# A graph network on one core: VectorE's order, TensorE's turn and the place of the mix inside a triple of tiles

### What is the reference?

```python
for l in range(5):
    edge_fea = concatenate([edge_attr[:, 3:] @ ew1[l], edge_attr[:, 0:3] @ ew2[l]], axis=-1)
    msg = norm[:, None] * (h[row] + edge_fea)
    agg = segment_sum(msg, col, num_segments=n)
    h = relu(concatenate([h, agg], axis=1) @ mlp_w[l] + mlp_b[l])
    h = (h - h.mean(0)) * rsqrt(h.var(0) + EPS) * bn_g[l] + bn_b[l]     # relu too, but for the last layer
```

### What does the change do?

VectorE builds the one-hot matrices of the next triple's first group at the end of a triple, ahead of the take of the second tile (`open_tile`). In the next triple it takes the dense tile ahead of the shared group's matrices. TensorE turns that tile ahead of the shared group; it was turned behind it. The first half of the mix moves from step 7 to step 4 of the dense part 0, the second from step 10 of part 0 to step 24, the start of part 2. A layer's last two stores (4 tiles and 1 tile) become one of 5. The least count of a triple's first groups is 2 where it was 1.

```diff
-                link(dve.tensor_scalar(n_1, n_1, -1.0, 1.0, ALU.add, ALU.max))
+                link(dve.tensor_scalar(n_1, n_1, -1.0, 2.0, ALU.add, ALU.max))
...
-                    for i in range(NB):
-                        nt = min(BT, NT - i * BT)
+                    for i in range(NB - 1):
+                        nt = BT if i < NB - 2 else BT + 1
...
+                    def open_tile(i):
+
+                        dve.reg_mov(n_a, start_h(i, 0))
+                        ones(neg_base[:, ds(i * 3, 1)])
+
                     def triple(i, head):
-                        n = start_h(i, 0)
-                        with dve.Fori(0, n):
+                        with dve.Fori(1, dve.snap(n_a, min_val=2, max_val=MAXG)):
                             ones(neg_base[:, ds(i * 3, 1)])
+                        if not head:
+                            take(i * 3 - 1, 5)
                         ones(neg_base[:, ds(i * 3, 1)], base_b[:, ds(i, 1)])
                         if not head:
-                            take(i * 3 - 1, 5)
                             place(i * 3 - 1, 2)
...
                         if not head:
                             stats_h(i - 1, 3 * P, 3)
+                        open_tile(i + 1)
                         take(i * 3 + 1, 1)
                         place(i * 3 + 1, 1)
...
                     def partly_dense():
+                        open_tile(0)
                         triple(0, True)
                         with dve.Fori(1, NTR) as i:
                             triple(i, False)
-                        n = start_h(NTR, 0)
-                        ones(neg_base[:, NT - 1:NT])
                         take(NT - 2, 5)
                         place(NT - 2, 2)
-                        with dve.Fori(0, n):
+                        with dve.Fori(0, dve.snap(n_a, min_val=2, max_val=MAXG)):
                             ones(neg_base[:, NT - 1:NT])
...
                         if head:
                             made()
+                        else:
+                            turn(i * 3 - 1)
...
-                        dense_sums(i, 0, () if head else {0: lambda: turn(i * 3 - 1), 7: lambda: mix_h(i * 3 - 3, 3, 0),
-                                                          10: lambda: mix_h(i * 3 - 3, 3, 1)})
+                        dense_sums(i, 0, () if head else {4: lambda: mix_h(i * 3 - 3, 3, 0)})
...
-                        dense_sums(i, 2)
+                        dense_sums(i, 2, () if head else {24: lambda: mix_h(i * 3 - 3, 3, 1)})
```

More of the change, by code:

```diff
@@ L78, in build @@
     assert NT % 3 == 1 and NTR % 4 == 0 and WIN_MAX > 0
-    assert KD == 2 and NC + K * (MINS + GG + 1) < COLS and REST > 0 and L >= 3
+    assert KD == 2 and NC + K * (MINS + GG + 2) < COLS and REST > 0 and L >= 3
     assert (NT - 1) % 4 == 0 and NT * X <= 512
@@ L1047, in layer @@
                         for s in range(4):
-                            pool.wait_ge(rows_stored[s], l * (32 * (NB // 4 + (s == 0))))
+                            pool.wait_ge(rows_stored[s], l * (32 * (NB // 4)))
                         gated(pool)
@@ L1210, in _ @@
                 col = counter(dve, "dve_column")
+                n_a = counter(dve, "dve_open")
                 CHAIN = 4
```

### Where does the old version spend its time?

How to read it: one execution, slowest core, us unless ns; L and a number is a source line. 1 busy time by engine, 2 the same in 40 slices (tenths; PEclk the granted TensorE clock), 3 DMA queues, 4 the chain that set the end, 5 groups by cost and what they waited for, 6 DMA issues and landing times. The chain is left out here.

```text
span 6349.7 us, 117441 instructions
## 1 busy us (share of the span) xinstructions
PE 4815.8 (76%) x25939; PEld 3073.1 (48%) x26234; DVE 2355.1 (37%) x7290; ACT 903.7 (14%) x2478; POOL 3667.9 (58%) x3615
## 2 busy tenths in 40 slices
PE   1402478888688887688885888868888777999998
PEld 0201344444344444344443444434444466888887
DVE  5834744444533334333334333343333531001012
ACT  1610000000200002000002000020000232222222
POOL 2888866666477775677766777757777333000014
PEclk9985588888699998799996999979999898999999
DMA  6373365555466665666655666656666541111113
GB/s 227 0 73 10 33 169 164 164 164 163 141 185 183 193 186 160 183 185 193 186 175 171 189 189 186 193 156 192 187 193 183 161 155 54 60 50 59 50 52 94
DMA packets 461894, 906.96 MB, mean 143 GB/s; under 512 B 157569, under 2 KB 284318, under 8 KB 449262
## 3 DMA queue, kind: packets, MB, share of 16 engines
q0 software_dynamic: 250192, 627.20, 36.9%
q1 hardware_dynamic: 157758, 147.03, 7.7%
q10 hardware_dynamic: 53856, 131.73, 6.2%
HBM read 779.74 MB, written 125.94 MB: 143 GB/s over the span
## 5 line engine op out<-in xcount | busy, mean ns | idle before, releaser
L1056 POOL DMA_INDIRECT sets<-rows,index x2960 | 2800.8, 946 | 1139.9 <-issue 875.3
L1505 PE MATMUL bank<-sets,row_out 128*128 x3206 | 1221.4, 413 | 501.8 <-SPq L1008 358.9
L1554 PE MATMUL bank<-resid,arena 128*128 128x512 bf16 x3700 | 1240.5, 380 | 0.0
L1556 PE MATMUL bank<-sets,arena 128*128 128x256 bf16 x3920 | 1069.6, 273 | 19.5 <-issue 11.9
L1506 PE MATMUL bank<-sets,row_out 128*128 x3280 | 964.1, 294 | 133.5 <-SPq L1008 107.9
L1237 DVE TENSOR_SCALAR row_out<-arena,neg_base 128x128 bf16 x2640 | 728.2, 339 | 629.1 <-issue 499.2
L1505 PEld LDWEIGHTS bank<-sets,row_out 128*128 x3280 | 339.4, 103 | 1058.2 <-issue 826.0
L2032 PE MATMUL bank<-sets,arena 128*128 128x256 f32 x2480 | 643.6, 387 | 18.5 <-ACT arena L2048 14.3
L376 POOL DMA_INDIRECT dense<-one,sets x320 | 541.1, 1691 | 199.5 <-issue 96.6
L1554 PEld LDWEIGHTS bank<-resid,arena 128*128 128x128 bf16 x3920 | 384.0, 98 | 513.9 <-issue 103.6
L1085 ACT ACTIVATE index<-arena x740 | 152.2, 206 | 3229.3 <-PE bank L1506 2198.0
(11 more groups left out here) (334 smaller groups left out, 4482.4 us busy)
## 6 DMA issues: line engine op xcount, KB each, us to landing
arena<-dense ACTq DMA_DIRECT2D x80, 1184.0 KB
sets<-rows,index POOLq DMA_INDIRECT x2960
arena<-dense ACTq DMA_DIRECT2D x81, 384.0 KB
rows<-resid SPq DMA_DIRECT2D x60, 512.0 KB, 3.0
expert_out<-arena SPq DMA_DIRECT2D x109, 256.0 KB, 2.9
dense<-feat_t SPq DMA_DIRECT2D x16, 1568.2 KB, 46.6
rows<-sets SPq DMA_DIRECT2D x60, 256.0 KB, 3.4
arena<-expert_in SPq DMA_DIRECT2D x54, 256.0 KB, 2.7
```

Source lines behind the costliest of these rows:

```text
L1056: pool.indirect_dma_start(got0_words[:, j, 0:W0 // 2] if first else got[:, j, :], None, rows0 if first else rows, bass.IndirectOffsetOnAxi ...
L1505: pe.matmul(to, ones, rows_here[:, ds(from_here + j * wide, 2 * D)], start=start, stop=False)
L1554: pe.matmul(bank[:, 5, 0:2 * D], dense_in_sb[:, u * P:(u + 1) * P], high_parts[:, u, :], start=u == 0, stop=False)
L1556: mm = pe.matmul(bank[:, 5, D:2 * D], dense_in_sb[:, u * P:(u + 1) * P], low_parts[:, u, :], start=False, stop=u == NT - 1)
```

### What were the times without the change?

| what | value |
|---|---|
| time, median of 3 runs | 6341.66 us (6332.02 to 6348.94) |
| profiled execution, its own time | 6351.39 us |
| its span | 6349.7 us |
| TensorE matmul busy | 4815.8 us, 76% |
| GpSimd busy | 3667.9 us, 58% |
| VectorE busy | 2355.1 us, 37% |
| gathers of the layers, L1056 | 2960, 946 ns each; idle ahead of them 1139.9 us |
| first layer, place (L1218) to the same place of the next triple | 1150.49 to 1204.07 us, 53.6 us |

### What happened to the run time?

New time over old: 1.0956, so slower.

The changed kernel takes 6948.36 us (median of 8 runs, 6943.34 to 6951.84) against 6342.44 us before in the same comparison (8 runs): ratio 1.0956, 95% interval 1.0944 to 1.0968. It is 606 us slower.

A forecast was written before the change was run, and what follows sets the result against it. The prediction took the five graph layers as deciding, with GpSimd's gathers setting the pace in later ones. Its terms, -32 + 14 - 6 = -24 us, took 6342 to about 6318 us, range 6270 to 6375.

The forecast's parts named there:

- gathers bound a later layer: Later graph layers: GpSimd's gathers set the pace; of 900 us only 32.4 stand under the wait for an index.
- moving one half of the mix out of the first stretch: First dense part: moving one mix portion out shortens it; the same 3.6 us then delays the third part's and next triple's first groups.
- Half of the later layers' true stall: Four later layers: GpSimd's true index stall is about 15 us a layer; half should go, 4 x 8 = 32 us saved.
- The 2.19 us stall: Later layer: one GpSimd index stall, said to come behind a first dense part that carries both portions of the mix.
- The first layer was to lose 14 us: First layer: the late place eats both gains, 54.5 us a triple against 53.6, 16 x 0.9 = 14 us lost.
- the wait for the turned dense tile, 6.31 us: First layer: VectorE idles 6.31 us for the turned dense tile; the early turn removes this wait.
- The strongest way to slower: Every layer: the late place starves TensorE of the third group, 1 us in each of 80 triples: 6420 us; slower 0.24.
- The 2 us a layer for the last tile: Each layer: the last tile begins some 2 us sooner; together with the larger last store, 6 us saved.
- the 4 us of the larger store: Last store of a layer: being larger, it costs about 1 us in four layers, counted within the 6 us saved.

### Why was the prediction wrong?

The prediction expected 6318 us, 24 us less than before; the kernel took 6948 us, 606 us more. The main cause is ScalarE's program order. The relu of the triple before waits for the mix, and the indices of the next groups stand behind that relu on the same engine. With the mix's second half moved to the third part of the dense product, the relu waited 18.7 us instead of 10.8 (the mean of 85 waits in each trace). In the triple of a later layer that was followed, three indices whose ring slots were free waited with it, and GpSimd, which sets the pace of the later layers, stood idle 10 us. Over the kernel GpSimd's wait for the index rose from 264.7 to 882.3 us, 618 us, and the time by 606. With the mix's second half put back alone, the kernel took 6282 us. With the half left late and two indices written ahead of the relu, VectorE still waiting, it took 6323 us; with VectorE's next two groups built ahead of its wait instead, 6972 us.

TensorE's granted clock fell too: from 2700 to 3300 us it was 0.84, against 0.98 before and 0.95 with two indices ahead. In one triple of the changed kernel TensorE waited 6.26 us for gathers and then ran at half clock for some 4 us (1.2 of 2.4 GHz; a pair of a group's matmuls took 0.64 us where it otherwise takes 0.33), and did so again, for some 2.5 us, after a wait of 2.64 us. After the first stretch TensorE had to wait for gathers again; only the second has no further wait between it and the late half. So about 1.3 us of that triple's delay passed through the clock (an estimate: four pairs, 0.31 us more each), where 8 us were lost a triple, and the kernel before has such a stretch too. By this triple the lower clock is a small part of the loss. It does not come from the late half by itself, since with the indices freed and the half still late the clock was back at 0.95.

Point by point:

- That gathers bound a later layer was right, and it is why the error became so large: each index held back is lost time on the engine that sets the pace.
- That moving one half of the mix out of the first stretch would delay only 3.6 us of TensorE's work was the step that failed. It followed the half on TensorE (3.6 us before the next group) and on VectorE (the place), but not to the third engine that waits for it. ScalarE's part in the loop was named only as the wait of GpSimd for an index, with no look at what stands ahead of that index on ScalarE. In place of 32 us saved, the later layers lost 512.
- Half of the later layers' true stall, 32 us, was to be saved by splitting the mix. True stall is what GpSimd waits for an index beyond the 0.3 us that pass ahead of a gather anyway. With two indices ahead of the relu the four later layers were 35 us shorter than before, and the stall fell by more than half, from 119.1 - 194 x 0.3 = 61 us to 56.3 - 135 x 0.3 = 16 us. That 35 lies near 32 does not show that the split saves it: that kernel also moves indices, and the register loads for them, ahead of the relu, and no run did so with the mix in its old place. The traces speak against the split alone as the source. Before, the index behind the relu came 2.12 us after it, released by TensorE; in the changed kernel 1.90 us pass at the same place though nothing is awaited. With ScalarE's order as it was, an earlier release could have brought that index forward by about 0.2 us (an estimate from these two waits). The 2.19 us stall that the prediction took as its example stands behind such a relu. The waits from 1680 us to 5800 us, before and then with two indices ahead:

```profile
POOL sets L1056 <- ACT index L1085: 119.1, 194, 3.2
```

```profile
POOL sets L1056 <- ACT index L1086: 56.3, 135, 2.2
```

- The first layer was to lose 14 us, since VectorE's late place would eat the gains of the early turn and the early group, with 54.5 us a triple where 53.6 stood before. It lost 87 us, and in one triple 58.7 us passed from one place of the first tile to the next (1170.94 to 1229.63 us). The early turn did remove the wait for the turned dense tile, 6.31 us in the triple that was read before: in this one that tile is placed without idling. With the indices freed the layer came within 3 us of before, and with the half put back it ended 66 us sooner than before. So the late half does eat that gain there, and the held indices cost the other 84 us. Whether the late place is what keeps the first layer from the 66 us when the indices are free was not tried.
- The strongest way to slower was put down to VectorE's late place starving TensorE, 1 us in each of 80 triples, 6420 us. The direction was right, the engine wrong and the price too low: the later layers lost 512 / 64 = 8 us a triple, and building VectorE's next two groups ahead of the place won nothing.
- The 2 us a layer for the last tile and the 4 us of the larger store were not measured by themselves; with the mix's second half put back, which keeps both, the four later layers changed by 2 us in sum.

The Trainium skill states in "TensorE: Matmul & The Clock Gate", section "Architectural detail: the array is 16× 32×32, not 1× 128×128", that the queues of ScalarE and VectorE are strictly first in, first out. The trace agrees: between the index at 3021.78 us and the relu at 3040.73 us ScalarE executed nothing, though three indices ran right behind the relu without a wait of their own.

### What carries over to other kernels?

Before a producer is moved later, list every engine that waits for its signal, and on each of them the instructions that stand behind that wait in program order; the price is that of the queue behind the wait, not that of the move. A short instruction that feeds the engine which sets the pace (here an index of 0.2 us) belongs ahead of any wait that may turn long. When a reordering of three parts loses, put the parts back singly: here the rest of the change was worth 0.9%, hidden under one moved line.

### What did the hardware show that was not expected?

A ring of four slots did not cover a block of 18.7 us on the engine that fills it, although four groups of gathers take 4 x 4 x 1.25 = 20 us of GpSimd (starts 1.25 us apart, as from 3044.70 us on with 0.95 busy and 0.30 of issue). The block did not begin with a full ring: after the last index ahead of it (3021.78 us) only ten more gathers started, 12.5 us of work. GpSimd ran out at 3034.65 us, 6 us before the relu began, and a further 4 us passed from the relu's start to the next gather's: the relu itself (1.05 us), 1.90 us in which ScalarE awaited nothing (its program starts the dense load and reads the registers of the next triple there), and the index. The wait that an engine shows on its own line (18.7 us) and the idle time that it causes elsewhere (10 us) thus differ by what was queued when it began.
